# Square roots moved from chunk 6 to chunk 4, and one wait instead of two, in a fused feed-forward kernel

## The chip, the cores and the metric

The kernel runs on the 8 cores of one Trainium2 chip. Each core does the same work on its own two of the 16 batch entries (4096 rows of 1024); nothing passes between cores. The metric is the device time of the slowest core, in microseconds (us).

## What is computed

```python
# x: (16, 2048, 1024) float32
x = x + attn(layernorm(x), w_qkv, w_o)      # softmax over an axis of length 1: the weights are all 1
x = x + ffn(layernorm(x), W_fc, ln_w, ln_b, W_proj)

def ffn(x, W_fc, ln_w, ln_b, W_proj):       # ternary(W): -1, 0 or 1, by mean(abs(W))
    h = einsum('btd,hd->bth', x, ternary(W_fc))      # 1024 -> 4096
    h = gelu(h)                                      # exact
    h = layernorm(h, ln_w, ln_b)                     # over the 4096
    return einsum('bth,dh->btd', h, ternary(W_proj)) # 4096 -> 1024
```

Because all attention weights are 1, the attention gives one row of 1024 numbers for each batch entry. It is worked out once, before the main loop.

## The kernel before

The program is written per engine, with semaphores by hand. A prologue (some 635 us) works out the attention rows `ATT`, turns both weight matrices into ternary bf16 (`qf_t`, `qp_t`) and keeps them in SBUF. Then the main loop runs over 16 tiles (i) of 256 rows, and in each over 32 chunks (j) of 128 hidden columns. To keep float32 accuracy with bf16 products, each activation is split into three bf16 parts, so every product is done three times.

For one chunk of one tile:
- TensorE: fc(j), 24 matmuls (`L699`) from `l2t_t` and `qf_t` into one of two banks `fc_ps`. It waits (`ss_gelu`) until gelu(j-2) has read that bank. Behind it comes proj(j-2), 12 matmuls (`L228`, `emit_proj`) from `gps_t` and `qp_t` into `proj_ps`; it waits on `sv_gdone` for the three parts. From j = 10 on, two transposes (`L680`) for the next tile follow.
- ScalarE: gelu(j), from `fc_ps` to `g`, adds to `ss_gelu`; square(j), from `g` to `gsq`, adds to `ss_gsq`. There is a single buffer for `g` and one for `gsq`, so gelu(j) waits on `sv_gdone` until VectorE has finished chunk j-1.
- VectorE: S1 += g, S2 += gsq (the sums for the second layernorm; copies for j = 0), then four instructions that scale g by `ln_w` and split it into `gps_t`. The last of them adds to `sv_gdone`.

Work around the chunks:
- At the end of a tile VectorE splits S1 and S2 (`sv_Ssplit`), TensorE transposes them (`L726`), ScalarE copies them back, and VectorE forms mean and variance of the second layernorm (`sv_rc3`). After chunk 1 of the next tile ScalarE loads the Sqrt table (`L495`), takes two roots, adds to `ss_r3` and loads the Gelu table again (`L502`). Ahead of chunk 2 VectorE does `emit_epilogue` for the tile before: it reads `proj_ps` and adds it to `x1s`. Only then (`sv_psr`) may proj(0) write `proj_ps`. POOL's queue stores the finished `x1s`.
- For the next tile VectorE adds `xs` and `ATT` and takes the statistics of the first layernorm (`emit_x1_stats`) after chunk 2 for the first 128 rows and after chunk 4 for the second 128; each ends in a reciprocal and adds to `sv_stat`. ScalarE turns them into roots, between a load of the Sqrt table (`L504`) and one of the Gelu table (`L510`), and adds to `ss_r2`. VectorE applies them (`emit_apply`, which waits on `ss_r2`) after chunks 5 and 6, and from chunk 7 to 22 splits the normalized rows in 16 blocks. SP's queue loads the rows.

All elementwise instructions go through a helper and so carry line `L51`; the helper puts a drain ahead of each, which shows as `L50`. Each engine works its instructions in the order in which they are written, so an instruction that waits holds up all behind it on its engine.

Of the kernel before, what the change touches and what calls it, by code (L numbers as in the profile page):

```python
# [64 lines left out]
def build_nc(nt=NTILE, do_b=True, do_main=True):  # L65
# [18 lines left out]
    with es:  # L84
# [305 lines left out]
        def _(scalar):  # L390
# [64 lines left out]
            def emit_group_evac(scalar, ip1, q):  # L455
                Bl, s_ = q // 3, q % 3
                tg_, d_ = Bl // 8, Bl % 8
                scalar.wait_ge(st_tr, 48 * ip1 + q + 1)
                dst = l2t[ip1 % 2][s_][d_][:, 128 * tg_:128 * tg_ + 128]
                scalar.activation(out=dst, in_=trp_ps[q % 2][:], func=AF.Copy)  # L460
                scalar.inc(ss_trev, 1)

            for i in range((nt + 1) if do_main else 0):
                if i >= 1:
                    ii = i - 1
                    for q in range(4):
                        scalar.wait_ge(st_trS, 4 * ii + q + 1)
                        sk, hh = q // 2, q % 2
                        dst_ = (S1 if sk == 0 else S2)[:, 128 * hh:128 * hh + 128]
                        scalar.activation(out=dst_, in_=trp_ps[q % 2][:], func=AF.Copy)  # L470
                        scalar.inc(ss_trS, 1)
                    if i == nt:
                        scalar.wait_ge(sv_rc3, i)
                        scalar.activation(out=r3c[0][:], in_=rc3c[0][:],
                                          func=AF.Sqrt, scale=quarc[:])
                        scalar.activation(out=r3c[1][:], in_=rc3c[1][:],
                                          func=AF.Sqrt, scale=quarc[:])
                        scalar.inc(ss_r3, 1)
                if i <= nt - 1:
                    if i == 0:  # L480
                        for q in range(48):
                            emit_group_evac(scalar, 0, q)
                    scalar.preload_act_table(AF.Gelu)
                    for j in range(32):
                        cglob = 32 * i + j
                        scalar.wait_ge(st_fcj, cglob + 1)
                        if cglob >= 1:
                            scalar.wait_ge(sv_gdone, cglob)
                        scalar.activation(out=g[j % 2][:], in_=fc_ps[j % 2][:],
                                          func=AF.Gelu)  # L490
                        scalar.inc(ss_gelu, 1)
                        scalar.activation(out=gsq[j % 2][:], in_=g[j % 2][:], func=AF.Square)
                        scalar.inc(ss_gsq, 1)
                        if j == 1 and i >= 1:
                            scalar.preload_act_table(AF.Sqrt)  # L495
                            scalar.wait_ge(sv_rc3, i)
                            scalar.activation(out=r3c[0][:], in_=rc3c[0][:],
                                              func=AF.Sqrt, scale=quarc[:])
                            scalar.activation(out=r3c[1][:], in_=rc3c[1][:],
                                              func=AF.Sqrt, scale=quarc[:])  # L500
                            scalar.inc(ss_r3, 1)
                            scalar.preload_act_table(AF.Gelu)  # L502
                        if j == 6 and i + 1 <= nt - 1:
                            scalar.preload_act_table(AF.Sqrt)  # L504
                            for tg in range(2):
                                scalar.wait_ge(sv_stat, 2 * (i + 1) + tg + 1)
                                scalar.activation(out=r2c[tg][:], in_=rcc[tg][:],
                                                  func=AF.Sqrt)
                                scalar.inc(ss_r2, 1)
                            scalar.preload_act_table(AF.Gelu)  # L510
                        if i + 1 <= nt - 1 and 11 <= j <= 31:
                            emit_group_evac(scalar, i + 1, 2 * (j - 11))
                            emit_group_evac(scalar, i + 1, 2 * (j - 11) + 1)
                    if i + 1 <= nt - 1:
                        for q in range(42, 48):
                            emit_group_evac(scalar, i + 1, q)
                    scalar.preload_act_table(AF.Sqrt)
# [214 lines left out]
        def _(vector):  # L732
            vector = _AutoDrain(vector)
# [159 lines left out]
            for i in range(nt):  # L893
                for j in range(32):
                    cglob = 32 * i + j
                    if j == 2 and i >= 1:
                        emit_epilogue(vector, i - 1)
                    vector.wait_ge(ss_gelu, cglob + 1)
                    if j == 0:
                        vector.tensor_copy(out=S1[:], in_=g[j % 2][:])  # L900
                    else:
                        vector.tensor_add(out=S1[:], in0=S1[:], in1=g[j % 2][:])
                    vector.wait_ge(ss_gsq, cglob + 1)
                    if j == 0:
                        vector.tensor_copy(out=S2[:], in_=gsq[j % 2][:])
                    else:
                        vector.tensor_add(out=S2[:], in0=S2[:], in1=gsq[j % 2][:])
                    if cglob >= 3:
                        vector.wait_ge(st_projj, cglob - 2)
                    gsl = gps[cglob % 3]  # L910
                    vector.tensor_scalar_mul(out=gsl[0][:], in0=g[j % 2][:],
                                             scalar1=lnw_c[:, j:j + 1])
                    vector.scalar_tensor_tensor(out=rrq1[:], in0=g[j % 2][:],
                                                scalar=lnw_c[:, j:j + 1],
                                                in1=gsl[0][:],
                                                op0=OP.mult, op1=OP.subtract)
                    vector.tensor_copy(out=gsl[1][:], in_=rrq1[:])
                    vector.tensor_tensor(out=gsl[2][:], in0=rrq1[:],
                                         in1=gsl[1][:], op=OP.subtract)
                    vector.inc(sv_gdone, 1)  # L920
                    if i + 1 <= nt - 1:
                        if j == 2:
                            emit_x1_stats(vector, i + 1, 0)
                        elif j == 4:
                            emit_x1_stats(vector, i + 1, 1)
                        elif j == 5:
                            emit_apply(vector, i + 1, 0)
                        elif j == 6:
                            emit_apply(vector, i + 1, 1)
                        elif 7 <= j <= 22:  # L930
                            emit_stage_block(vector, i + 1, j - 7)
                if i >= 1:
                    vector.wait_ge(st_trS, 4 * i)
                _split3(vector, S1[:], Ss[0][:], Ss[1][:], Ss[2][:], rrq1[:])
                _split3(vector, S2[:], Ss[3][:], Ss[4][:], Ss[5][:], rrq1[:])
                vector.inc(sv_Ssplit, 1)
                vector.wait_ge(ss_trS, 4 * (i + 1))
                for tg in range(2):
                    vector.reduce_sum(out=m3c[tg][:],
                                      in_=S1[:, 128 * tg:128 * tg + 128], axis=AX)  # L940
                    vector.reduce_sum(out=q3c[:],
                                      in_=S2[:, 128 * tg:128 * tg + 128], axis=AX)
                    vector.tensor_scalar_mul(out=m3c[tg][:], in0=m3c[tg][:], scalar1=INV_H)
                    vector.tensor_mul(out=t3c[:], in0=m3c[tg][:], in1=m3c[tg][:])
                    vector.scalar_tensor_tensor(out=var3c[:], in0=q3c[:], scalar=INV_H,
                                                in1=t3c[:], op0=OP.mult, op1=OP.subtract)
                    vector.tensor_scalar_add(out=var3c[:], in0=var3c[:], scalar1=EPS)
                    vector.reciprocal(out=rc3c[tg][:], in_=var3c[:])
                vector.inc(sv_rc3, 1)
# [34 lines left out]
```

## Time and profile before

| | us |
|---|---|
| median of 3 runs | 3553.13 |
| lowest, highest of the 3 | 3550.01, 3809.73 |
| the profiled execution | 3549.58 |
| its span on the slowest core (core 3) | 3548.0 |
| spans of the 8 cores | 3540.6 to 3548.0 |
| TensorE matmuls busy | 2900.5 |
| VectorE busy | 2239.9 |
| ScalarE busy | 906.9 |

The page counts an engine as busy while an instruction of it runs. A wait is idle time of an engine, put down to the instruction that released it. PE is TensorE's matmul side and PEld its weight loads, DVE is VectorE, ACT ScalarE. PEclk is the granted clock of TensorE as a share of full speed.

### The profile page before, as it was taken

To read this page: it belongs to the slowest core of one execution; us is meant where nothing else is said; L and a number is where in the kernel's file an instruction comes from. 1 tells how busy PE (TensorE), PEld (TensorE's weight loads), DVE (VectorE), ACT (ScalarE), POOL (GpSimd) and SP (SyncE) were. 2 spreads that over 40 slices of the span, in tenths; PEclk is the share of its full clock that TensorE was granted. 3 is DMA by queue.
4 is the path that set the end of the run, shared out by engine and by line. 5 is a ranking of instruction groups with operands and counts; after the bars stand their busy time and mean duration, and the time that the engine had idled before them with its cause. 6 is when DMAs were issued, how large, how long until landed. Compare 5 with 4: busy or idle time off the path is not lost.

```text
span 3548.0 us, 66923 instructions; the slowest of 8 cores (3540.6 to 3548.0 us)
## 1 busy us (share of the span) xinstructions
PE 2900.5 (82%) x22170; PEld 1960.3 (55%) x22170; DVE 2239.9 (63%) x5462; ACT 906.9 (26%) x2163; POOL 71.5 (2%) x148
## 2 busy tenths in 40 slices
PE   0002251999999999999999999999999999999996
PEld 0002140666666666666666666666666666666664
DVE  5667775657575656566666666665656565657544
ACT  1114400222222222222222222222222222222211
POOL 0000112000000000000000000000000000000000
PEclk9999999999999999999999999999999999999998
DMA  4447732000000000000000000000000000000000
GB/s 144 124 136 226 238 114 78 13 13 13 13 13 13 13 13 13 13 13 13 13 13 13 13 13 13 13 13 13 13 13 13 13 7 19 7 19 1 13 1 13
DMA packets 38403, 130.26 MB, mean 37 GB/s; under 512 B 7216, under 2 KB 7344, under 8 KB 38064
## 3 DMA queue, kind: packets, MB, share of 16 engines
q1 hardware_dynamic: 18864, 67.22, 6.1%
q10 hardware_dynamic: 9216, 33.56, 3.0%
q0 software_dynamic: 9984, 25.20, 2.0%
q8 instruction: 184, 3.01, 0.3%
q14 instruction: 155, 1.27, 0.1%
HBM read 109.15 MB, written 16.78 MB: 35 GB/s over the span
## 4 chain that ended last, share of the span: by engine, by line
PE 65%; DVE 14%; DVEq 5%; DMA 5%; ACT 4%; issue 4%; ACTq 1%; POOL 1%; SPq 0%; POOLq 0%
PE proj_ps L228 32%; PE fc_ps L699 31%; DVEq L50 5%; DMA x1s<-wpT 3%; DVE gps_t L51 3%; DVE x1s L51 2%; DVE cols L51 2%; DVE bnp L51 2%; DVE rrq L51 2%; DMA xs<-wfcT 2%; PE trp_ps L680 1%; ACT ATT L51 1%; ACTq L50 1%; DVE l2t_t L51 1%; ACT qp_t L51 1%
## 5 line engine op out<-in xcount | busy, mean ns | idle before, releaser
L228 PE MATMUL proj_ps<-qp_t,gps_t 128*128 128x512 bf16 x6144 | 1430.2, 384 | 58.0 <-DVE x1s L51 57.4
L699 PE MATMUL fc_ps<-l2t_t,qf_t 128*128 128x256 bf16 x12288 | 1444.4, 275 | 0.7 <-ACT l2t_t L51 0.7
L699 PEld LDWEIGHTS fc_ps<-l2t_t,qf_t 128*128 128x128 bf16 x12288 | 1200.5, 99 | 177.1 <-issue 0.8
L228 PEld LDWEIGHTS proj_ps<-qp_t,gps_t 128*128 128x128 bf16 x6144 | 604.5, 99 | 700.8 <-issue 96.2
L51 ACT ACTIVATE g<-fc_ps 128x256 f32<-128x256 f32 x512 | 196.2, 383 | 1918.4 <-PE fc_ps L699 1280.0
L51 DVE TENSOR_TENSOR S<-S,g 128x256 f32<-128x256 f32 x496 | 211.0, 425 | 595.4 <-ACT g L51 580.3
L51 DVE SCALAR_TENSOR_TENSOR rrq<-g,lnw_c,gps_t 128x256 f32<-128x256 f32 x512 | 248.4, 485 | 39.3 <-issue 1.0
L51 ACT ACTIVATE l2t_t<-trp_ps 128x128 bf16<-128x128 f32 x768 | 212.8, 277 | 154.9 <-PE trp_ps L680 95.7
L51 DVE TENSOR_TENSOR gps_t<-rrq,gps_t 128x256 bf16<-128x256 f32 x512 | 217.5, 425 | 41.5 <-issue 4.4
L51 DVE TENSOR_TENSOR S<-S,gsq 128x256 f32<-128x256 f32 x496 | 211.0, 425 | 39.6 <-issue 3.4
L533 PE MATMUL trp_ps<-identb,l2t_t 128*128 128x128 bf16 x48 | 6.6, 299 | 266.4 <-DVE l2t_t L51 265.1
L51 ACT ACTIVATE gsq<-g 128x256 f32<-128x256 f32 x512 | 213.4, 417 | 42.6 <-issue 1.8
L51 DVE TENSOR_SCALAR gps_t<-g,lnw_c 128x256 bf16<-128x256 f32 x512 | 180.9, 353 | 42.0 <-issue 2.7
L51 DVE CAST gps_t<-rrq 128x256 bf16<-128x256 f32 x512 | 150.6, 294 | 38.8 <-issue 1.3
L533 PEld LDWEIGHTS trp_ps<-identb,l2t_t 128*128 128x128 bf16 x48 | 4.0, 123 | 268.7 <-issue 268.0
L680 PEld LDWEIGHTS trp_ps<-identb,l2t_t 128*128 128x128 bf16 x768 | 75.3, 98 | 129.3 <-issue 50.3
L680 PE MATMUL trp_ps<-identb,l2t_t 128*128 128x128 bf16 x768 | 115.8, 222 | 32.6 <-DVE l2t_t L51 16.2
L51 DVE TENSOR_TENSOR rrq<-xs,l2t_t 128x128 f32<-128x128 f32 x256 | 74.8, 292 | 20.6 <-issue 1.8
L51 DVE TENSOR_TENSOR l2t_t<-rrq,l2t_t 128x128 bf16<-128x128 f32 x256 | 74.7, 292 | 20.1 <-issue 1.2
L51 ACT ACTIVATE cols<-cols 128x1 f32<-128x1 f32 x96 | 22.4, 233 | 225.1 <-DVE cols L51 220.2
L373 POOL DMA_DIRECT2D out<-x1s x32 | 17.1, 533 | 2919.6 <-DVE x1s L51 2919.6
L51 DVE TENSOR_REDUCE cols<-S 128x1 f32<-128x128 f32 x64 | 18.3, 286 | 90.1 <-ACT S L51 86.6
(129 smaller groups left out, 1455.3 us busy)
## 6 DMA issues: line engine op xcount, KB each, us to landing
x1s<-wpT ACTq DMA_DIRECT2D x64, 512.0 KB, 4.4
xs<-x SPq DMA_DIRECT2D x64, 512.0 KB, 3.7
xs<-wfcT SPq DMA_DIRECT2D x64, 512.0 KB, 5.0
out<-x1s POOLq DMA_DIRECT2D x32, 512.0 KB, 2.9
x1s<-wvT POOLq DMA_DIRECT2D x8, 512.0 KB, 7.3
x1s<-woT POOLq DMA_DIRECT2D x8, 512.0 KB, 7.1
l2t_t<-gps_t POOLq DMA_DIRECT2D x96, 0.2 KB, 1.6
xs<-ident SPq DMA_DIRECT2D x1, 64.0 KB, 9.1
```

What stands on the lines that cost most here:

```text
L50: self._eng.drain()
L51: ins = attr(*a, **kw)
L228: last = tensor.matmul(out=proj_ps[tg][:, 512 * hh:512 * hh + 512], lhsT=gps[cglob % 3][s][:, 128 * tg:128 * tg + 128], rhs=qp[jj][:, 512 ...
L373: gpsimd.dma_start(out=og[gr, :, :], in_=x1s[gr % 4][:]).then_inc(sm_outs[gr % 4], 16)
L533: last = tensor.matmul(out=trp_ps[g_ % 2][:], lhsT=lhs, rhs=identb[:], start=(s_ == 0), stop=(s_ == 2), skip_group_check=True)
L680: tensor.matmul(out=trp_ps[ql % 2][:], lhsT=lhs, rhs=identb[:], start=True, stop=True, skip_group_check=True).then_inc(st_tr, 1)
L699: last = tensor.matmul(out=fc_ps[j % 2][:], lhsT=qf[d][:, 128 * j:128 * j + 128], rhs=l2t[i % 2][s][d][:], start=(s == 0 and d == 0), stop ...
```

## The change

```diff
@@ -500,7 +500,7 @@
                                               func=AF.Sqrt, scale=quarc[:])
                             scalar.inc(ss_r3, 1)
                             scalar.preload_act_table(AF.Gelu)
-                        if j == 6 and i + 1 <= nt - 1:
+                        if j == 4 and i + 1 <= nt - 1:
                             scalar.preload_act_table(AF.Sqrt)
                             for tg in range(2):
                                 scalar.wait_ge(sv_stat, 2 * (i + 1) + tg + 1)
@@ -895,12 +895,11 @@
                     cglob = 32 * i + j
                     if j == 2 and i >= 1:
                         emit_epilogue(vector, i - 1)
-                    vector.wait_ge(ss_gelu, cglob + 1)
+                    vector.wait_ge(ss_gsq, cglob + 1)
                     if j == 0:
                         vector.tensor_copy(out=S1[:], in_=g[j % 2][:])
                     else:
                         vector.tensor_add(out=S1[:], in0=S1[:], in1=g[j % 2][:])
-                    vector.wait_ge(ss_gsq, cglob + 1)
                     if j == 0:
                         vector.tensor_copy(out=S2[:], in_=gsq[j % 2][:])
                     else:
```

First, the two table loads and the two roots of the first layernorm's statistics, with their waits on `sv_stat`, stand behind square(4) instead of behind square(6) in ScalarE's order. Second, VectorE waits once in each chunk, for square(j), ahead of S1; before, it waited for gelu(j) ahead of S1 and for square(j) ahead of S2. Instructions, operands and buffers are otherwise the same.

## Rows read from the trace of the kernel before

**Rows 1.** The page, part 1: busy us (share of span) and instructions.

```profile
PE 2900.5 (82%) x22170; PEld 1960.3 (55%) x22170; DVE 2239.9 (63%) x5462; ACT 906.9 (26%) x2163; POOL 71.5 (2%) x148
```

**Rows 2.** Waits of TensorE from 600 us on: waiter, releaser, total us, times, longest.

```profile
PE proj_ps L228 <- DVE x1s L51: 57.4, 15, 4.1
...
PE proj_ps L228 <- DVE gps_t L51: 0.3, 1, 0.3
```

**Rows 3.** Timeline, boundary ahead of tile 3: start us, us, engine, line, instruction, [idle before].

```profile
1173.17 9.48 PE L699 MATMUL fc_ps<-l2t_t,qf_t 128*128 128x256 bf16 x72
...
1178.07 0.42 ACT L51 ACTIVATE gsq<-g 128x256 f32<-128x256 f32 x1
...
1178.63 0.29 DVE L51 COPY S<-gsq 128x256 f32<-128x256 f32 x1 [0.19 <-ACT gsq L51]
1179.00 0.35 DVE L51 TENSOR_SCALAR gps_t<-g,lnw_c 128x256 bf16<-128x256 f32 x1
...
1181.39 0.42 ACT L51 ACTIVATE gsq<-g 128x256 f32<-128x256 f32 x1
1181.46 0.43 DVE L51 TENSOR_TENSOR S<-S,g 128x256 f32<-128x256 f32 x1 [0.67 <-ACT g L51]
...
1186.35 4.44 PE L228 MATMUL proj_ps<-qp_t,gps_t 128*128 128x512 bf16 x12 [3.70 <-DVE x1s L51]
```

**Rows 4.** Busy time by stretch, fc(0) and proj(0); after POOL the granted clock.

```profile
1173.00:1177.50 4.50, 4.50 (x30) 3.44 (x30) 2.57 (x14) 1.84 (x3) 0.00 (x0) 0.65 0.00 0
...
1186.30:1190.80 4.50, 4.45 (x14) 1.79 (x15) 4.24 (x4) 0.00 (x0) 0.00 (x0) 0.62 0.01 4
```

**Rows 5.** Timeline of the same tile, chunks 4 to 6.

```profile
1202.89 0.42 ACT L51 ACTIVATE gsq<-g 128x256 f32<-128x256 f32 x1
1202.96 0.43 DVE L51 TENSOR_TENSOR S<-S,g 128x256 f32<-128x256 f32 x1 [0.67 <-ACT g L51]
...
1209.18 0.17 DVE L51 RECIPROCAL cols<-cols 128x1 f32<-128x1 f32 x1
1209.43 0.42 DVE L51 TENSOR_TENSOR S<-S,g 128x256 f32<-128x256 f32 x1
...
1211.46 2.78 PE L699 MATMUL fc_ps<-l2t_t,qf_t 128*128 128x256 bf16 x24
1211.79 0.42 DVE L51 TENSOR_TENSOR gps_t<-rrq,gps_t 128x256 bf16<-128x256 f32 x1
...
1213.25 1.28 ACT L504 ACT_TABLE_LOAD   x1
...
1214.09 2.75 PE L228 MATMUL proj_ps<-qp_t,gps_t 128*128 128x512 bf16 x12
1214.60 0.49 ACT L51 ACTIVATE cols<-cols 128x1 f32<-128x1 f32 x2
1214.96 0.21 DVE L51 TENSOR_SCALAR cols<-bno,cols 128x1 f32<-128x1 f32 x1 [2.74 <-ACT cols L51]
...
1216.14 0.42 DVE L51 TENSOR_TENSOR S<-S,g 128x256 f32<-128x256 f32 x1
```

**Rows 6.** Timeline of core 6, the same boundary.

```profile
1171.47 8.02 PE L699 MATMUL fc_ps<-l2t_t,qf_t 128*128 128x256 bf16 x72
...
1174.90 0.42 ACT L51 ACTIVATE gsq<-g 128x256 f32<-128x256 f32 x1
...
1175.93 0.29 DVE L51 COPY S<-g 128x256 f32<-128x256 f32 x1
...
1184.03 5.28 PE L228 MATMUL proj_ps<-qp_t,gps_t 128*128 128x512 bf16 x12 [4.54 <-DVE x1s L51]
```

**Rows 7.** Chain of work, last two projections of a tile: first and last of 15.

```profile
801.92 5.18 PE proj_ps L228 x24
...
3334.98 5.18 PE proj_ps L228 x24
```

**Rows 8.** Cores: span and mean granted clock.

```profile
core 6: 3546.5 us, clock 0.981
```

## Prediction

> **What bounds the kernel now.** I read the page's engine shares first [rows 1]: TensorE's matmuls are busy 2900.5 of 3548.0 us, VectorE 2239.9, ScalarE 906.9. The waits of TensorE after 600 us, the main loop, come next [rows 2]. They say two things. TensorE waits for VectorE's chunk results (`gps_t`, the input of the second product) once, for 0.3 us in all. It waits 57.4 us, in 15 pieces of up to 4.1 us, for `x1s` of VectorE: that is the epilogue of the tile before, which must empty `proj_ps` before chunk 0 of the new tile may write it. So inside a tile TensorE sets the pace, and at each of the 15 boundaries the chain ScalarE, VectorE, epilogue does. A delay on VectorE counts in the boundary chain at once, and elsewhere only when it outlasts the slack. The question for each edit is therefore: on which side of the slack does it land?
>
> I write fc(j), gelu(j), square(j), S1(j), S2(j), proj(j) for the work of chunk j of a tile, and done(j) for the end of VectorE's last instruction for it.
>
> The boundary in the timeline [rows 3]: fc(0) to fc(2) start at 1173.17; fc(0)'s last matmul releases gelu(0); square(0) follows at 1178.07, then S1, S2 and the scaling on VectorE, then gelu(1), and after chunk 1 the epilogue; proj(0) starts at 1186.35, after a wait of 3.70 us. The granted clock by stretches [rows 4] was 0.65 over fc(0) and 0.62 over proj(0), after the two pauses of the boundary, which is a mix of 1.2 and 2.4 GHz; proj(0) took 4.44 us where proj(5) shows 2.75 [rows 3, 5].
>
> **Edit 1, the removed wait for gelu.** VectorE now waits for square(j) before S1(j), not only before S2(j). No instruction is added or removed. S1(j) starts later by what square takes, unless VectorE is late anyhow.
> - Chunk 0: square(0) ends at 1178.07 + 0.42 = 1178.49 and S2 started 0.14 later, at 1178.63. Now S1 starts there, S2 one pitch later (1179.00 - 1178.63 = 0.37), the scaling at 1179.37 instead of 1179.00: +0.37 [rows 3].
> - Chunk 1: square(1) ends at 1181.39 + 0.42 = 1181.81; S1(1) starts at 1181.95 instead of 1181.46: +0.49 [rows 3].
> - Both lie in the boundary chain with TensorE already waiting, so proj(0) comes 0.86 later, at 1187.21. ScalarE's own square root for the epilogue moves by 0.37 only and stays earlier than VectorE.
> - Chunks 2 and 3: VectorE is busy with the epilogue and the first statistics while gelu and square run, so nothing is added. Chunk 4: S1(4) started at 1202.96, square(4) ended at 1202.89 + 0.42 = 1203.31; with 0.14 it is 1203.45: +0.49 more, 1.35 in all [rows 5]. proj(4) doesn't see it. It is the chunk ahead of edit 2, so it counts there.
> - Later chunks: +0.49 where VectorE is idle before S1. Cover: from fc(j) to proj(j) TensorE has fc(j+1), fc(j+2) and two projections to do, some 10 us (each takes about 2.6: 24 matmuls of the last two projections run 5.18 [rows 7], and 1214.09 - 1211.46 = 2.63 for fc(7) [rows 5]); gelu, square and VectorE's chain of 2.8 are done in about 4. If that cover were gone it would cost 0.49 a chunk, 240 us in all; the 0.3 us of [rows 2] says how far away that is.
>
> **Edit 2, the square roots moved from chunk 6 to chunk 4.** The same four ScalarE instructions (two table loads of 1.28, two tiny square roots of 0.49 together [rows 5]) and two waits on `sv_stat`. Nothing moves past a DMA queue; SP and POOL see no change. At chunk 6 the statistics were long finished and it was VectorE that waited, 2.74 us, for the roots [rows 5]. At chunk 4 the order inverts: VectorE issues the second statistics only after done(4), and ScalarE now stands in front of them with gelu(5) and square(5) queued behind. Working [rows 5], with 1.35 for VectorE and 0.86 for TensorE from edit 1:
> - the reciprocal that ends the second statistics: 1209.18 + 0.17 + 1.35 = 1210.70. The first table load and the first root are hidden before it.
> - second root 1210.83 to 1211.08 (0.13 for the semaphore, half of the pair's 0.49), load of the Gelu table 1211.10 to 1212.38, gelu(5) 1212.45 to 1212.83. In before nothing stood between done(4) and gelu(5).
> - fc(7) overwrites the bank gelu(5) reads. It was due at 1211.46 + 0.86 = 1212.32 and can start at 1212.97: wait 0.65.
> - square(5) ends at 1213.34, S1(5) starts at 1213.48. From S1(5) to done(5) were 1211.79 + 0.42 - 1209.43 = 2.78, so done(5) is 1216.26 and proj(5) starts at 1216.40. After fc(7) TensorE is there at 1215.60: wait 0.80.
> - Together 1.45: proj(5) at 1216.40 against 1214.09 + 0.86 = 1214.95.
> - What is late next: nothing on TensorE. VectorE applies the first root without waiting (1.18, as from 1214.96 to S1(6) at 1216.14 [rows 5]), so done(6) comes at 1216.26 + 0.08 + 1.18 + 2.78 = 1220.30, and proj(6) is due at 1216.40 + 5.2 = 1221.60; after that VectorE, with less work in a tile than TensorE [rows 1], gains slack. The 2.74 saved on VectorE only refills slack. That is why I book no gain for it.
>
> The one term I can't read from an equal row is the table switch. The load L504 starts at 1213.25, takes 1.28, and the next activation starts at 1214.60: 1.35 for a switch [rows 5]. The Trainium skill (ScalarE: Activation LUTs, What ACT_TABLE_LOAD costs) counts a drain of about 1380 ns on top of the 1283 ns; by that, gelu(5) would be 1.38 later and the kernel 14 x 1.38 = 19 us slower than my sum. The row, of the very instruction that is moved, has no room for such a drain: I give that less than 1 in 100, and the sum keeps 1.35.
>
> **How the clock bounds the sum.** From proj(0) to proj(5) went 27.74 us (1186.35 to 1214.09), with about 1.8 of slow clock in it (4.44 against some 2.6). In the changed kernel the same stretch is 29.19 (1187.21 to 1216.40), set by VectorE and ScalarE whatever TensorE's clock: a shorter or longer slow stretch there gives nothing back and costs nothing more. At fc(0) it does matter. Core 6 shows the other form [rows 6]: its fc(0) to fc(2) ran in 8.02 where core 3 needed 9.48, its VectorE was held by the previous tile's variance work until S1(0) at 1175.93, and proj(0) came 12.56 us after fc(0)'s start, against 13.18 on core 3. In that form square(0) is over (1174.90 + 0.42 = 1175.32) before VectorE is free, so edit 1 costs 0.49 only: 13.05.
> - fc(0) stays slow: 0.86 + 1.45 = 2.31 a tile.
> - fc(0) runs fast: 13.05 - 13.18 + 1.45 = 1.32 a tile.
>
> **Sum.** 14 tiles (1 to 14) have both parts. Tile 0 has no epilogue ahead and so more slack: between 0 and 1.45, I take 0.7. Tile 15 has no next tile: only its boundary, -0.13 to 0.86. At the end of the kernel S1(31)'s 0.49 lies under the last projections. High: 14 x 2.31 + 0.7 + 0.9 = 34; low: 14 x 1.32 + 0.7 - 0.1 = 19. The rows don't say which clock form the new spacing of the boundaries brings, so I take the middle, 26.5. The profiled execution took 3549.6 (span 3548.0), which gives 3576; the median of the runs is 3.5 above that execution. I say 3577, 0.7% slower.
>
> **Rivals.**
> - *The clock pays for it.* Core 6 waits 4.54 where core 3 waits 3.70, and yet its span is 1.5 shorter (3546.5 [rows 8] to 3548.0): so far longer waits were met by shorter slow stretches. The tiles of the slowest core are spaced evenly, (3334.98 - 801.92) / 14 = 180.93 [rows 7]. Were that to hold for the new waits, the time would be 3549.6 + 0 to 5, say 3552: not slower. Against it: the stretch to proj(5) is now set by the other engines. 10 in 100.
> - *The roots cost nothing*, as a statistics chain or a switch faster than I put it leaves fc(7) and proj(5) on time; that takes a gelu(5) 1.45 earlier. Only edit 1 remains: 15 x 0.86 = 13, 3563. 8 in 100.
> - *The new waits drop the clock too.* Two waits of 0.65 and 0.80 with fc(7) between them. If proj(5) and what follows ran as proj(0) does, 1.84 longer (4.44 against 2.6), it would be 14 x 1.84 = 26 more: 3602. For it: both pauses of the boundary are followed by slow stretches. Against: those are some 4 us each. The Trainium skill (TensorE: Matmul & The Clock Gate, A second HAM failure mode: psum-queue depth-cycling) has frequent short idles between groups of matmuls make the gate oscillate; that is this rival's mechanism, and no row here has a pair of short waits to test it. 11 in 100.
> - *The other side: VectorE's 2.74 was worth something.* If lateness of VectorE after chunk 5 reached TensorE, 15 x 2.74 = 41 would come off: 3508. It decides only if TensorE waits for `gps_t` in chunks 5 to 8, and [rows 2] has 0.3 us for the whole loop. 1 in 100.
>
> **Numbers.** My forecast has 70 in 100, its own range 3566 to 3588. 3562 to 3602 leaves out the first and the last rival and little else, about 2 in 10. Faster or slower by over 2% is about what a measurement of this kernel can tell from no change. For slower (over 3624) it would need the high sum, the clock and a dearer switch together: 3 in 100. Faster: 1 in 100. Within 2%: 96.
>
> **What would show it.** After edit 1: S1 always after square, waits for `x1s` at the boundary of about 4.6 instead of 3.8. After edit 2: 14 waits of fc(7) on ScalarE's `g`, about 0.65 each (more where proj(0) ran fast), 14 to 15 waits of proj(5) on `gps_t`, about 0.8 each; ScalarE waiting some 5 us on VectorE's `cols` before a root; VectorE's waits of 2.7 us for roots gone. The prediction is wrong if TensorE has no wait for `g`, if the granted clock falls after fc(7), or if the tile spacing of 180.93 stays.

## Result and profile after

| | before | after |
|---|---|---|
| median of 10 runs, us | 3553.22 | 3583.49 |
| lowest run, us | 3550.01 | 3574.66 |
| profiled execution, us | 3549.58 | 3574.66 |
| span of its slowest core, us | 3548.0 (core 3) | 3573.1 (core 7) |

The changed kernel takes 1.0074 times as long as before (95% interval 1.0061 to 1.0087), so 0.7% or some 26 us slower. In some executions one half of the chip ran at a lower clock: the ratio leaves out those over 1% longer for it, the two medians contain them (so they lie 30 apart), and the column "spans" of the table further down takes, of every execution, only the halves at the usual clock. The profiled executions differ by 25.1.

The waits of TensorE from 600 us on in the kernel after, beside [rows 2]:

```profile
PE proj_ps L228 <- DVE x1s L51: 73.9, 15, 5.4
...
PE proj_ps L228 <- DVE gps_t L51: 7.8, 14, 0.7
PE fc_ps L699 <- ACT g L51: 5.1, 6, 1.4
```

All three places that the prediction named have grown: 57.4 to 73.9 for the epilogue, 0.3 to 7.8 for the chunk results, none to 5.1 for gelu. The other signs that the prediction named are there too: no wait of VectorE for gelu ahead of S1 is left in its list, 393 for square have come, its waits for the roots fell from 42.4 us in all to 0.9, and ScalarE now waits for the reciprocals, 81.1 where it was 4.2:

```profile
ACT cols L51 <- DVE cols L51: 81.1, 16, 5.5
```

In the chain of work the last two projections of a tile, first and last of 15, beside [rows 7]:

```profile
803.81 5.18 PE proj_ps L228 x24
...
3358.96 5.18 PE proj_ps L228 x24
```

The spacing is (3358.96 - 803.81) / 14 = 182.51 us a tile where it was 180.93: 1.58 x 14 = 22 of the 25. Another 1.8 was there before the main loop began (the first fc(0) starts at 637.22 on core 7, it was 635.41 on core 3), in code that the change doesn't touch. That start differs from core to core by more than this (on core 7 of the kernel before it was 629.16), so the 1.8 is chance. Tile 0 gives 0.1 and the last tile 1.2.

One tile in the timeline of the kernel after, core 7, with a fast fc(0); it answers to [rows 3, 5, 6]:

```profile
1178.90 8.02 PE L699 MATMUL fc_ps<-l2t_t,qf_t 128*128 128x256 bf16 x72
...
1183.37 0.29 DVE L51 COPY S<-g 128x256 f32<-128x256 f32 x1
...
1187.06 0.42 DVE L51 TENSOR_TENSOR S<-S,g 128x256 f32<-128x256 f32 x1 [1.17 <-ACT gsq L51]
...
1191.96 5.28 PE L228 MATMUL proj_ps<-qp_t,gps_t 128*128 128x512 bf16 x12 [5.05 <-DVE x1s L51]
...
1209.12 0.43 DVE L51 TENSOR_TENSOR S<-S,g 128x256 f32<-128x256 f32 x1 [1.17 <-ACT gsq L51]
...
1215.35 0.16 DVE L51 RECIPROCAL cols<-cols 128x1 f32<-128x1 f32 x1
...
1215.65 0.20 ACT L51 ACTIVATE cols<-cols 128x1 f32<-128x1 f32 x1 [5.11 <-DVE cols L51]
1215.87 1.28 ACT L510 ACT_TABLE_LOAD   x1
1217.22 0.39 ACT L51 ACTIVATE g<-fc_ps 128x256 f32<-128x256 f32 x1
...
1218.13 2.78 PE L699 MATMUL fc_ps<-l2t_t,qf_t 128*128 128x256 bf16 x24
1218.26 0.42 DVE L51 TENSOR_TENSOR S<-S,g 128x256 f32<-128x256 f32 x1 [2.74 <-ACT gsq L51]
...
1221.18 2.75 PE L228 MATMUL proj_ps<-qp_t,gps_t 128*128 128x512 bf16 x12 [0.27 <-DVE gps_t L51]
```

Read it from the bottom up. proj(5) waits for done(5); S1(5) waited 2.74 for square(5); gelu(5) stood behind the Gelu table load; the load stood behind the second root, for which ScalarE had waited 5.11 on VectorE's reciprocal. That is the inversion that the prediction described. VectorE's wait did not vanish: before, 2.74 stood ahead of the normalisation; now 2.74 stand ahead of S1(5), in the chain.

The same kernel and core one tile earlier, TensorE alone, with a slow fc(0):

```profile
995.71 9.69 PE L699 MATMUL fc_ps<-l2t_t,qf_t 128*128 128x256 bf16 x72
1009.97 4.34 PE L228 MATMUL proj_ps<-qp_t,gps_t 128*128 128x512 bf16 x12 [4.57 <-DVE x1s L51]
...
1036.06 2.78 PE L699 MATMUL fc_ps<-l2t_t,qf_t 128*128 128x256 bf16 x24 [0.90 <-ACT g L51]
1039.49 2.75 PE L228 MATMUL proj_ps<-qp_t,gps_t 128*128 128x512 bf16 x12 [0.65 <-DVE gps_t L51]
```

And the granted clock over fc(0) and proj(0) of the first of these tiles, then over fc(0) of the second, in the busy time by stretch (after POOL the granted clock):

```profile
1178.90:1181.60 2.70, 2.70 (x27) 2.43 (x26) 1.51 (x8) 1.71 (x3) 0.00 (x0) 1.00 0.00 0
1192.00:1197.00 5.00, 5.00 (x12) 1.68 (x13) 4.74 (x4) 0.00 (x0) 0.53 (x1) 0.50 0.01 3
995.70:999.80 4.10, 4.10 (x25) 3.05 (x24) 2.22 (x11) 1.73 (x3) 0.00 (x0) 0.58 0.01 2
```

Where fc(0) ran at 2.4 GHz throughout (1.00), proj(0) ran wholly at 1.2 GHz (0.50). The two forms of [rows 3] and [rows 6], which before belonged to different cores, now mix in the tiles of each core. In both, proj(0) to proj(5) takes nearly the same: 29.22 and 29.52. In the second of them VectorE paused for 0.42 between two instructions of chunk 4 (ahead of 1029.42), for nothing that the profile shows, and such a pause now counts, because VectorE is in the chain.

### The profile page after: what moved, and what is told of

It reads as the page before. It is cut to its first block, busy times and chain, and to the rows that moved or that the text cites. A ratio compares the mean times of both kernels' runs of the same rounds, so it can differ in the third digit from the quotient of the medians.

```text
span 3573.1 us, 66411 instructions; the slowest of 8 cores (3564.5 to 3573.1 us)
## 1 busy us (share of the span) xinstructions
PE 2895.5 (81%) x22170; PEld 1954.5 (55%) x22170; DVE 2239.5 (63%) x5462; ACT 908.0 (25%) x2163; POOL 71.5 (2%) x148
## 4 chain that ended last, share of the span: by engine, by line
PE 64%; DVE 15%; DMA 5%; ACT 5%; DVEq 4%; issue 4%; ACTq 1%; POOL 1%; SPq 0%; POOLq 0%
PE proj_ps L228 32%; PE fc_ps L699 30%; DVEq L50 4%; DVE x1s L51 3%; DMA x1s<-wpT 3%; DVE cols L51 3%; DVE bnp L51 2%; DVE gps_t L51 2%; DMA xs<-wfcT 2%; DVE rrq L51 1%; PE trp_ps L680 1%; ACTq L50 1%; DVE S L51 1%; ACT ATT L51 1%; ACT gsq L51 1%
## 5 line engine op out<-in xcount | busy, mean ns | idle before, releaser
L228 PE MATMUL proj_ps<-qp_t,gps_t 128*128 128x512 bf16 x6144 | 1436.7, 385 | 81.8 <-DVE x1s L51 73.9
L51 DVE TENSOR_SCALAR gps_t<-g,lnw_c 128x256 bf16<-128x256 f32 x512 | 180.9, 353 | 42.8 <-PE proj_ps L228 2.2
L51 DVE CAST l2t_t<-xs 128x128 bf16<-128x128 f32 x256 | 58.2, 227 | 24.4 <-issue 1.3
```

The source lines that it names most:

```text
L51: ins = attr(*a, **kw)
L228: last = tensor.matmul(out=proj_ps[tg][:, 512 * hh:512 * hh + 512], lhsT=gps[cglob % 3][s][:, 128 * tg:128 * tg + 128], rhs=qp[jj][:, 512 ...
```

## Where the time of a tile goes

To compare kernels I cut each tile at three starts of matmuls in the trace: fc(0), proj(0), proj(5) and the next fc(0). The table has the mean over tiles 1 to 14 of core 7 in the profiled execution; the sums of the other cores agree within 0.4. The last columns are the sum, its difference from before times 14, the mean span of the cores in all executions against that of the kernel before in the same series (each good to 1 or 2 us; the change itself against the series of the first four experiments), and the measured ratio to before with its interval. The three variants between "both" and "no table loads" are made from the changed kernel, the last four kernels from the kernel before.

| kernel | fc(0) to proj(0) | proj(0) to proj(5) | proj(5) to next fc(0) | sum | x 14 | spans | ratio |
|---|---|---|---|---|---|---|---|
| before | 13.34 | 27.68 | 139.94 | 180.96 | | | |
| edit 1 alone | 13.68 | 28.35 | 139.79 | 181.82 | +12 | +14 | 1.0044 (1.0030 to 1.0058) |
| edit 2 alone | 13.14 | 28.38 | 139.48 | 181.00 | +1 | +2 | 1.0012 (0.9994 to 1.0030) |
| both (the change) | 13.71 | 29.35 | 139.44 | 182.50 | +22 | +24 | 1.0074 (1.0061 to 1.0087) |
| change, split waits in chunks 0, 1 | 13.01 | 29.35 | 139.45 | 181.81 | +12 | +13 | 1.0073 (1.0041 to 1.0105) |
| change, split waits in chunks 4, 5 | 13.55 | 28.58 | 139.46 | 181.59 | +9 | +8 | 1.0027 (1.0016 to 1.0037) |
| change, roots at chunk 5 | 13.54 | 28.34 | 139.44 | 181.32 | +5 | +9 | 1.0028 (1.0017 to 1.0039) |
| no table loads at the tile's end | 12.91 | 28.00 | 138.62 | 179.53 | -20 | -21 | 0.9941 (0.9926 to 0.9956) |
| and the epilogue early | 9.31 | 26.13 | 139.34 | 174.78 | -87 | -92 | 0.9751 (0.9736 to 0.9766) |
| and two small moves | 8.84 | 26.38 | 140.09 | 175.31 | -79 | -84 | 0.9766 (0.9747 to 0.9784) |
| early epilogue and edit 1 | 9.57 | 26.14 | 140.39 | 176.10 | -68 | -74 | 0.9794 (0.9780 to 0.9808) |

## Experiments

### Edit 1 alone

The roots go back behind square(6) in the changed kernel:

```diff
-                        if j == 4 and i + 1 <= nt - 1:
+                        if j == 6 and i + 1 <= nt - 1:
```

> Edit 1 alone: VectorE waits once per chunk, for square(j); the roots stay behind square(6). Chain theory: proj(0) comes 0.49 to 0.86 us later after each boundary, but behind it nothing but TensorE sets the pace, so the slow clock of proj(0) can shrink and give it back; between 0 and 13 us over the kernel before, likely under 6, with no wait for g and almost none for gps_t inside a tile. Rival, the two edits simply add: 15 x 0.86 = 13 us, whatever the clock.

Measured: 1.0044 (11 to 21 us), median 3567.27. The rival has the time (13): my theory that the clock gives the time back is wrong. TensorE's waits, and beside them [rows 2]:

```profile
PE proj_ps L228 <- DVE x1s L51: 74.2, 15, 5.5
PE proj_ps L228 <- DVE gps_t L51: 1.5, 3, 0.7
```

The wait at the boundary alone is as long here as in the changed kernel, so it is wholly edit 1's. The table shows the form in which it costs, and it isn't the rival's 0.86 of delay: 0.34 more up to proj(0) and 0.67 more from there to proj(5), less 0.15 behind it. The second part is clock: TensorE waits there for 1.5 us in all of the loop, and 0.60 of the 0.67 is proj(0) itself, which takes 4.98 in the mean where it took 4.38, at 1.2 GHz for longer. The wait ahead of proj(0) grew by 1.14 (from fc(2)'s end, 3.81 to 4.95), and fc(0) to fc(2), fast in more tiles, gave 0.80 of it back (9.53 to 8.73). Why the clock falls this way isn't shown.

### Edit 2 alone

The roots go behind square(4) in the kernel before:

```diff
-                        if j == 6 and i + 1 <= nt - 1:
+                        if j == 4 and i + 1 <= nt - 1:
```

> Edit 2 alone: the roots behind square(4), both waits of VectorE kept. Chain theory: without edit 1's 0.49 at chunk 4 and with S1(5) released by gelu(5), fc(7) is 0.16 late and proj(5) 0.47 late, so proj(0) to proj(5) takes 28.2 us instead of 29.2; at most 14 x 0.47 = 7 us over the kernel before. Rival, the moved roots cost the 1.45 us a tile by themselves: 14 x 1.45 = 20 us.

Measured: 1.0012 (-2 to 11 us), which isn't clear of no change; the rival's 20 is out. The stretch from proj(0) to proj(5) is 28.38 where 28.2 was forecast. The waits have the two expected kinds, 0.36 in 11 tiles for g (0.16 forecast) and 0.18 in 14 for gps_t, together 0.46 a tile (0.47 forecast):

```profile
PE proj_ps L228 <- DVE x1s L51: 57.6, 15, 4.1
PE fc_ps L699 <- ACT g L51: 4.0, 11, 0.5
PE proj_ps L228 <- DVE gps_t L51: 2.5, 14, 0.5
```

So the chain does cost, 0.70 a tile up to proj(5), and yet the kernel is hardly slower: the last column of stages gives 0.46 back, and the first 0.20. The experiment with the roots at chunk 5 shows where the 0.46 comes from.

Alone, the edits cost 14 and 2 by the spans, together 24. The remaining 8 (9 by the tiles) is their meeting. It isn't in one place: of 0.64 a tile that the change has over the sum of the two, 0.30 lie in the stretch to proj(5), where edit 1's later S1 stands in the chain that edit 2 makes, 0.23 lie ahead of proj(0), and 0.11 behind proj(5), where both edits alone gain and the gain comes only once.

One tile of this kernel, on core 2, says something about the clock:

```profile
1894.78 10.68 PE L699 MATMUL fc_ps<-l2t_t,qf_t 128*128 128x256 bf16 x72
1909.05 2.83 PE L228 MATMUL proj_ps<-qp_t,gps_t 128*128 128x512 bf16 x12 [3.60 <-DVE x1s L51]
```

Here fc(0) to fc(2) ran at 1.2 GHz for their first 4 us at least (granted clock 0.50 over 1894.8:1898.8), and proj(0) ran at full speed (1.00) behind a pause of 3.60. So a pause of this length is not always followed by a slow proj(0).

### The change without edit 1 in chunks 0 and 1

The first line stands ahead of S1, the two last ahead of S2:

```diff
-                    vector.wait_ge(ss_gsq, cglob + 1)
+                    vector.wait_ge(ss_gelu if j < 2 else ss_gsq, cglob + 1)
...
+                    if j < 2:
+                        vector.wait_ge(ss_gsq, cglob + 1)
```

> The changed kernel, but in chunks 0 and 1 VectorE waits for gelu ahead of S1 and for square ahead of S2, as before. This takes edit 1 out of the boundary alone. Chain theory: from the start of fc(0) to proj(0) 12.6 us (fast clock) or 13.2 (slow) instead of 13.05 or 14.1, and proj(0) to proj(5) still 29.2; 14 x 0.83 to 14 x 1.45, so 12 to 21 us over the kernel before, 8 to 13 under the changed one. Rival, the boundary part doesn't matter: same as the changed kernel.

Measured: 1.0073 with a wide interval (15 to 37 us), from two executions that lie far apart, 3566.54 and 3590.71; this ratio can't decide. The spans can: 13 over the kernel before and 11 under the changed one, where 12 to 21 and 8 to 13 were forecast. The trace agrees: 13.01 up to proj(0) instead of 13.71, and 29.35 from there to proj(5), to the hundredth as in the changed kernel. So the rival is out, edit 1 at the boundary costs some 10 us of the change, and the second stretch is set by what happens in chunks 4 and 5 and not by the boundary.

### The change without edit 1 in chunks 4 and 5

The same edit with `j in (4, 5)` for `j < 2`.

> The changed kernel, but in chunks 4 and 5 VectorE waits for gelu ahead of S1 and for square ahead of S2, as before; edit 1 stays at the boundary. Chain theory: S1(4) is released 0.49 us earlier and S1(5) 0.5 earlier, so proj(0) to proj(5) falls from 29.2 to 28.2 us while from fc(0) to proj(0) stays at 13.05 or 14.1. With edit 1 alone measured at +14 us and the last 0.5 to 1 us of each of 14 tiles gone: 14 to 20 over the kernel before, 6 to 14 under the changed one. Rival, edit 1 costs at the boundary alone: same time as the changed kernel.

Measured: 1.0027 (6 to 13 us), some 17 under the changed kernel by the ratios (0.0047 x 3553), 16 by the spans. The direction is that of the theory, the rival is out, and the forecast of 14 to 20 over before was too high. proj(0) to proj(5) fell to 28.58 (28.2 forecast), and TensorE's wait for g is down to 0.7 us in 2 places. In chunks 4 and 5 alone, waiting for gelu instead of square is worth (29.35 - 28.58) x 14 = 11 us. The 28.58 is TensorE's own pace again: proj(0) takes 5.06 in the mean here.

### The change with the roots one chunk later

```diff
-                        if j == 4 and i + 1 <= nt - 1:
+                        if j == 5 and i + 1 <= nt - 1:
```

> The changed kernel with the roots one chunk later, behind square(5). Same instructions, same waits. Chain theory: the second statistics are done while gelu(5) and square(5) run, nothing that TensorE needs stands behind them, so proj(0) to proj(5) falls from 29.2 to what TensorE itself needs (26 to 27.8, by the clock), and the time is that of edit 1 alone (0 to 13 us over the kernel before). Rival, any early place of the table loads costs: stays at the changed kernel's +26 us.

Measured: 1.0028 (6 to 14 us), median 3562.05: 16 under the changed kernel, with the same instructions and the same waits. There is no wait for g or gps_t left in TensorE's list, and proj(0) to proj(5) is 28.34. The price of edit 2 is its place: behind square(4) it stands ahead of a gelu that TensorE needs and behind statistics that need done(4).

It also came out under edit 1 alone (1.0044), by 5.6 us, which I had not forecast. The table puts most of it into the last column of stages, 139.44 against 139.79 (139.94 in the kernel before). The starts of TensorE's matmuls in the kernel before and in this one name two places. From proj(9) to fc(12), with the two transposes behind chunk 11 between them, went 3.04 in the mean of the tiles of core 7 and now 2.70; from fc(8) to proj(6), where TensorE waits for gps_t, 2.75 and now 2.62. That is 0.34 and 0.13 of the 0.50 a tile. In the waits of the matmuls these pieces hardly show; in the list of the weight loads the first one is a part of this, here of the kernel before, from 660 us on:

```profile
PEld trp_ps L680 <- issue: 20.5, 53, 0.7
```

and of the kernel with the roots at chunk 5:

```profile
PEld trp_ps L680 <- issue: 13.8, 30, 0.7
```

One tile of the kernel before, at chunk 11:

```profile
1598.22 0.38 ACT L51 ACTIVATE g<-fc_ps 128x256 f32<-128x256 f32 x1 [3.35 <-DVE gps_t L51]
...
1599.18 0.64 ACT L51 ACTIVATE l2t_t<-trp_ps 128x128 bf16<-128x128 f32 x2
...
1599.57 0.10 PEld L680 LDWEIGHTS trp_ps<-identb,l2t_t 128*128 128x128 bf16 x1 [0.43 <-issue]
```

The second pair of transposes waits for ScalarE's copies of the first, which stand behind gelu(11), which waited for done(10). With the roots at chunk 6 VectorE loses 2.74 us there, and it is still late at chunk 10: its S1(6) starts 2.2 later after proj(0) (core 7, mean) than with the roots at chunk 5, S1(10) 1.5 and S1(11) 0.5 later. So, with edit 1 in, moving the roots forward by one chunk is a gain (5.6 us), and by two a loss.

### No table loads at the end of a tile

On the kernel before, as are all that follow. The first load stands ahead of chunk 0, the second behind the last transposes:

```diff
-                    scalar.preload_act_table(AF.Gelu)
+                    if i == 0:
+                        scalar.preload_act_table(AF.Gelu)
...
-                    scalar.preload_act_table(AF.Sqrt)
+                    if i == nt - 1:
+                        scalar.preload_act_table(AF.Sqrt)
```

> The kernel before without the two table loads at the end of each of the first 15 tiles (Sqrt after the last transposes, Gelu ahead of chunk 0): nothing between them needs the Sqrt table. TensorE waits 20 us for ScalarE's copies of S behind the first of these loads (16 waits of 1.3). Chain theory: fc(0) starts 1.28 us earlier at 15 boundaries, 19 us off, about 3534; the clock may add to it (a shorter pause ahead of fc(0), whose slow clock costs 1.4 a tile now: down to 3513) or take some back. Rival, the tile spacing of 180.93 is held by the clock's slow stretches: no change, 3553.

Measured: 0.9941 (16 to 26 us off), median 3535.99. The wait for the copies of S is 4.3 us where it was 20:

```profile
PE proj_ps L228 <- DVE x1s L51: 72.2, 15, 5.3
PE trp_ps L682 <- ACT l2t_t L51: 7.6, 15, 0.5
PE trp_ps L728 <- ACT S L51: 4.3, 18, 0.6
```

The rival, that slow stretches of the clock hold the tile spacing at 180.93, is out: 179.53. But the clock didn't add to the gain either; the wait for the epilogue grew to 72.2, since fc(0) is mostly fast now and TensorE arrives earlier.

### The epilogue early

On top of the last one. ScalarE takes the roots of the second layernorm one chunk earlier; VectorE's epilogue is split, `emit_epilogue` keeps only what reads `proj_ps`, and `emit_epilogue_b` does the work with U and V, one half at a time:

```diff
-                        if j == 1 and i >= 1:
+                        if j == 0 and i >= 1:
...
-                    if j == 2 and i >= 1:
-                        emit_epilogue(vector, i - 1)
+                    if i >= 1:
+                        if j == 1:
+                            emit_epilogue(vector, i - 1)
+                        elif j == 2:
+                            emit_epilogue_b(vector, i - 1, (0,))
+                        elif j == 3:
+                            emit_epilogue_b(vector, i - 1, (1,))
```

Statistics after chunks 4 and 6, roots behind square(7), normalisation after chunks 7 and 8, blocks after chunks 9 to 24.

> As the last one, and the boundary chain shortened: ScalarE takes the second layernorm's roots after chunk 0 instead of chunk 1, VectorE empties proj_ps ahead of chunk 1, and does the rest of the epilogue, half by half, ahead of chunks 2 and 3; the next tile's statistics move to chunks 4 and 6, the roots to 7, the normalisation to 7 and 8, the blocks to 9 to 24. Chain theory: proj(0) is released 3.4 us earlier, its wait is nearly gone and with it its slow clock (1.8): 15 x 5.2 = 78 off, with the 19 of the last one 97: about 3455; waits of proj(1) to proj(5) on gps_t up to 1 us a tile may take 15 back. Rival, VectorE's 8.6 us of epilogue only moves the wait to later chunks: 3500 or more.

Measured: 0.9751 (0.9736 to 0.9766), median 3467.41, 2.5% under the kernel before. About 3455 was forecast, with up to 15 to come back, and the rival (3500 or more) is out. TensorE's waits and one boundary:

```profile
PE proj_ps L228 <- DVE x1s L51: 20.6, 15, 1.7
PE trp_ps L684 <- DVE l2t_t L51: 8.6, 14, 1.1
```

```profile
1172.28 2.66 DVE L51 SCALAR_TENSOR_TENSOR x1s<-proj_ps,cols,x1s 128x1024 f32<-128x1024 f32 x2
...
1173.93 2.62 PE L228 MATMUL proj_ps<-qp_t,gps_t 128*128 128x512 bf16 x11 [1.30 <-DVE x1s L51]
```

The pause ahead of proj(0) is 1.30 instead of 3.70 [rows 3], and proj(0) runs at full speed (granted clock 1.00 over 1173.9:1176.5). The record of this core lacks the first of the twelve matmuls; on core 7, which has all, the same boundary shows a pause of 1.09 and 2.83 for proj(0), where it took 4.44 before. Both are in the table, 4.0 less up to proj(0) and 1.5 less up to proj(5). Part of it came back: the blocks start two chunks later, and the first transposes of a tile wait for block 0, 8.6 us in all; from proj(8) to fc(11) now go 3.72 where it was 2.70, 14 us in 14 tiles. There was no wait for gps_t at all.

### Two small moves on top

The two small products for the mean term behind the two instructions that empty proj_ps; the blocks after chunks 8 to 23, with the second half's normalisation ahead of block 1.

> The kernel with the early epilogue, and two small moves in VectorE's order: the two tiny products for the mean term come behind the two instructions that empty proj_ps (0.58 us off the boundary chain), and the 16 blocks go to chunks 8 to 23, with the second half's normalisation ahead of block 1. Theory: the wait for x1s falls from 1.4 to 0.8 us a boundary, and the 14 waits of the first transposes for block 0 (up to 1.1) go: 15 to 25 us under the 3461 to 3467 of the early epilogue, about 3445. Rival, VectorE is then late for chunks 2 to 9 and TensorE waits on gps_t: no gain.

Measured: 0.9766 (0.9747 to 0.9784), no gain over 0.9751 (about 3445 was forecast; by the spans it is 7 slower than the early epilogue); the rival's result, by a different way than it said:

```profile
PE trp_ps L684 <- ACT l2t_t L51: 24.7, 29, 1.5
PE proj_ps L228 <- DVE x1s L51: 10.7, 13, 1.1
```

The boundary wait fell as forecast, from 20.6 to 10.7, and the wait for block 0 went. In its place the second pair of transposes waits for ScalarE's copies (24.7, it was 7.6). One row of the timeline at chunk 11:

```profile
1225.26 0.57 PE L684 MATMUL trp_ps<-identb,l2t_t 128*128 128x128 bf16 x2 [1.42 <-ACT l2t_t L51]
```

VectorE has one block more to do in chunks 8 to 10 than in the early epilogue (counted from proj(0), S1(10) starts 2.0 later), gelu(11) comes later, and the copy stands behind it.

### Edit 1 on the kernel with the early epilogue

VectorE waits for square(j) ahead of S1(j), as in the changed kernel; all else is as in the early epilogue.

> Edit 1 on top of the kernel with the early epilogue. There only chunk 0 lies ahead of the epilogue, and TensorE waits for it 1.4 us a boundary. Theory: where fc(0) is slow, S1(0) is 0.37 later and so is proj(0), and that wait leads to no slow clock; where fc(0) is fast, VectorE's variance work ends later than square(0) and nothing changes: 0 to 15 x 0.37 = 6 us over the early epilogue. Behind the boundary VectorE has no idle time ahead of S1 in chunks 1 to 8 and elsewhere there is slack. Rival, the merged wait costs its 0.86 to 1 us a tile wherever the epilogue stands: 13 to 15 us over the early epilogue.

Measured: 0.9794 (0.9780 to 0.9808), 0.0043 or 15 us over the early epilogue. The theory (0 to 6) is wrong and the rival's size is right, but not its place:

```profile
PE trp_ps L684 <- DVE l2t_t L51: 21.1, 14, 2.0
PE proj_ps L228 <- DVE x1s L51: 16.7, 15, 1.5
```

The wait at the boundary is no longer than in the early epilogue (16.7 in all against 20.6, each on its slowest core), and the stretch up to proj(0) only 0.26 a tile. The wait of the first transposes for VectorE's block 0 grew from 8.6 to 21.1, by 0.9 a tile. The merged wait delays VectorE by about 0.5 in a chunk where it is idle ahead of S1, and these delays pile up: counted from proj(0) on core 7, S1(3) starts as before, S1(4) 0.48 later, S1(6) 0.95 later and S1(10) still 0.94. My expectation that VectorE has no idle time there in chunks 1 to 8 was wrong for chunks 4 and 6.

## Why the prediction was right, and where it wasn't

The time (3577 forecast, 3574.66 to 3583.49 by execution or median), the sign and the size (0.7%) are right, and so are the places. That the sum comes out so near is in part luck: 26.5 was forecast and 25.1 came between the profiled executions, but 14 x 1.58 = 22 of it in the tiles, where 25.5 was forecast, and 1.8 by chance in the prologue. Step by step:

- **Edit 1 at the boundary, +0.49 or +0.86.** Forecast were 13.05 from fc(0) to proj(0) with a fast fc(0) and 13.18 + 0.86 = 14.04 with a slow one. The two tiles shown have 13.06 (1178.90 to 1191.96) and 14.26 (995.71 to 1009.97). Right. The waits for x1s are 4.9 in the mean (73.9 / 15) where about 4.6 was forecast, as fc(0) now runs fast more often.
- **The clock form, middle of two.** On core 7 the forms alternate through the tiles, and the mean is 13.71. This is +0.37 over before, and the middle of -0.13 and 0.86 is 0.37. Taking the middle for want of a row was a choice that came out well, which is luck; nothing in the rows of before had shown it.
- **Edit 2, the chain to proj(5), 29.19.** Measured 29.22 and 29.52 in the two tiles, 29.35 in the mean. The experiments with roots at chunk 5 and with split waits in chunks 4 and 5 show the cause, each by taking it away. Right, and 1.67 over before instead of 1.45: the mean of before is 27.68 and not 27.74, and the tiles go from 29.16 to 29.89, as small pauses of VectorE like the 0.42 shown now count too.
- **The waits that would show it.** The forecast of 14 waits of fc(7) for g of 0.65 each was wrong in count: there are 6, with 5.1 us. In most of the other tiles proj(0) took 5.0 to 5.3 and not 4.3, TensorE came to fc(7) later and found gelu(5) done. The 14 waits of proj(5) are there, with 0.56 each and not 0.80. The sum was not touched by this, because the stretch to proj(5) is set by VectorE and ScalarE, as the prediction argued; only the share of it that shows as a wait was.
- **"I book no gain" for the earlier roots.** Wrong, by 0.5 us a tile, 7 in all: proj(5) to the next fc(0) went from 139.94 to 139.44. VectorE's lateness after chunk 6 had reached TensorE: 0.34 a tile by the transposes at chunk 11, and 0.13 by gps_t ahead of proj(6), in pieces that the list of waits, with its 0.3 us, doesn't add up. I read that list and not the spacing of the matmuls. This error (-0.50) and that in the chain (1.67 for 1.45) have opposite signs. The last rival had put 1 in 100 on this being worth 2.74 a tile; it was worth 0.5.
- **The table switch.** The row's 1.35 held: from 1215.87 to gelu(5) at 1217.22 is 1.35. In the other tile shown it is 1.36 (1034.17 to 1035.53). The drain of some 1380 ns which the Trainium skill (ScalarE: Activation LUTs, What ACT_TABLE_LOAD costs) adds to a load does not show here either.
- **The rivals.** The new waits did not drop the clock: proj(5) and fc(8) behind a pair of waits of 0.90 and 0.65 ran in 2.75 and 2.78, with a granted clock of 1.00 over 1036.1:1045.0. So the oscillation at short idles that the Trainium skill describes (TensorE: Matmul & The Clock Gate, A second HAM failure mode: psum-queue depth-cycling) doesn't set in at pauses of this size here. "The clock pays for it" fell in the change and, against my expectation, in edit 1 alone too. "The roots cost nothing" fell in the change, and is nearly true of edit 2 alone (+2 by the spans), where the chain's cost and the gain at chunk 11 cancel.

What stays open: why before and with edit 2 alone the tiles keep one spacing near 180.9 although waits and clock forms differ between cores (core 6 waits 12 us more than core 3 and is done 1.5 earlier), while with edit 1 the two forms mix on every core. Why a later proj(0) gets more slow time, and so 0.60 of edit 1's cost a tile, is not explained either. No run changed the clock without changing the waits.

## What to carry to other kernels

A wait merged into a later one delays its engine wherever that stood idle ahead of it, and whether the delay is in the chain that sets the time must be looked up chunk by chunk; two edits can meet there and cost more together (24) than one by one (14 and 2). Before moving a blocking instruction forward in an in-order engine, compare what it waits for with what stands behind it: one chunk later these roots cost nothing, here they held up a gelu. When an engine has slack on the average, look for its lateness at every consumer, transposes and weight loads included, not only at the largest one, and compare the spacing of the starts, which also shows what is too short for a list of waits.

## What the runs showed of the hardware

In the tiles shown of the kernels before and after, a pause of TensorE of 3.7 to 5.1 us was followed by matmuls at 1.2 GHz (proj(0) in 4.3 to 5.3 us); pauses of 0.65 to 1.3 us were not (2.75 to 2.83). It isn't the pause alone: behind 3.60 us, after an fc(0) that itself ran slow for long, proj(0) took 2.83 (edit 2 alone, core 2). The slow time after a pause isn't fixed either: with the same kernel and core it was 4.34 and 5.28 for the same twelve matmuls. Of edit 1's cost, 0.86 a tile in all, 0.60 is a proj(0) at 1.2 GHz for longer.
